# Eight numbers of a hand-written step table: turns, second and third score pass and greater-of moved by one to four steps

## The chip, the cores and the metric

The kernel runs on one core of a Trainium2 chip. The metric is the device time of one execution in microseconds; the profile shows one further execution of the same program, with a record of each instruction of the five engines (PE, DVE, ACT, POOL, and SP, which here only issues DMAs).

## The reference: what is computed

The input is x with 4 batches of 512 tokens of width 128. An expert layer (8 experts, each token to one of them), a differential attention with 16 heads of width 8, and the same expert layer again are each added to x. The change touches the attention only:

```python
s1 = jnp.einsum('bhqd,bhkd->bhqk', q, k1) * SCALE
s2 = jnp.einsum('bhqd,bhkd->bhqk', q, k2) * SCALE
...
attn_exp = jax.nn.softmax(s1, axis=-1)          # causal
attn_noise = jax.nn.softmax(s2, axis=-1)        # causal
attn = attn_exp - lam * attn_noise
denom = jnp.maximum(jnp.sum(jnp.abs(attn), axis=-1, keepdims=True), 1e-06)
out = jnp.einsum('bhqk,bhkd->bhqd', attn / denom, v)
```

The kernel gets the sum of |a - b| as 2 * sum(max(a, b)) - sum(a) - sum(b), and so needs a third pass of scores in which the noise part is already scaled by the logarithm of a coefficient.

## The kernel before

The attention works in 16 quads (4 heads of one batch each). A quad takes 11 steps for its first pass, and one global step counter g runs through `step_pe`, `step_dve`, `step_act`, `step_pool` and `step_sp`; each engine executes its part of step g, then of step g+1, in program order, and semaphores alone hold it back. Rows of a timeline give start, duration, engine, line and, in brackets, the idle time before and what ended it. A constant such as `TURN_MAX = 12` says at which g after the start 11n of quad n a stage of quad n is issued, so in any step several quads are in work, at different stages. I call g modulo 11 the place of a step (0 to 10).

The stages of a quad, in order, with their lines:

- First pass, `scores_pe` (L899 mask, L915 scores): one group per step at g = 11n + s, reduced by DVE to row maxima (L1197, `max_dve`).
- POOL splits the maxima into three bf16 parts (L1357 to L1363), PE turns them (L1014, at `TURN_MAX`), ACT copies them out, and SP sends them through DRAM into the operand `stack` (L1467 `maxima<-mT`, wait for its landing, then L1470 `stack<-maxima`).
- Second pass, `scores_t_pe` (L929, from `SCORES_T` on, 11 groups): transposed scores less the maxima, exp on ACT (L1077 to L1080), causal cut on POOL (L1329), sums on PE (L960, two steps later).
- From the sums DVE makes a coefficient (`COEF`), ACT its logarithm (`LOG`), POOL splits it (L1375 to L1381), PE turns it (L1025, at `TURN_LOG`), and SP sends it the same way (L1475, L1479).
- Third pass, `scaled_pe` (L943, six units k0 to k5 at `T_AT`): exp on ACT (L1089), cut on POOL (L1344), greater-of on DVE (L1224, at `U_AT`), its sums on PE (L973, at `USUM_AT`).

The first-pass, second-pass and third-pass groups take turns in three PSUM pair buffers, in program order, so PE may fill a group only when the group three before it has been read (by DVE for a first-pass group, by ACT for the others). In a step with a third-pass unit the order is second, third, first pass, so each kind then has one buffer.

SP also loads the operands of later quads: `load_sp` issues six L1461 DMAs ten steps ahead of quad n's start, and waits first (from n = 5 on) until k5 of quad n - 5 is on record, because its slot of `stack` is used again. Once per batch, `store_sp` writes the next batch's operands (L1449, three DMAs each at batch steps 12, 16 and 20).

Of the kernel before, what the change touches and what calls it, by code (L numbers as in the profile page):

```python
# [71 lines left out]
SUMS_AFTER = {1: [(0, 0)], 3: [(0, 1)], 5: [(1, 0)], 7: [(1, 1)], 8: [(2, 0)], 9: [(2, 1)], 10: [(3, 0), (3, 1)]}  # L72


TURN_MAX, SCORES_T, SUM_LAG = 12, 16, 2
SUMS_DONE = SCORES_T + SLOTS - 1 + SUM_LAG
COPY_SUMS, BACK, COEF, LOG, TURN_LOG = [SUMS_DONE + k for k in (1, 2, 3, 4, 6)]
T_AT = [37, 38, 40, 41, 43, 44]
U_AT = [t + 1 for t in T_AT]
USUM_AT = [42, 43, 45, 46]  # L80
LOAD_AHEAD = 10
FINISH = 2 * SLOTS + BACK + 2

NEXT_NORM, NEXT_PROJ, NEXT_V = 4, (8, 12, 16), 20
STEPS_B = QPB * SLOTS
OUT_TURN = FINISH + STEPS_B - SLOTS + 2
OUT_PROJ, ROUTE_NORM, ROUTE_SCORE, ROUTE_RANK = OUT_TURN + 2, OUT_TURN + 9, OUT_TURN + 11, OUT_TURN + 19
# [3 lines left out]
def build(nc, x, wq, wk1, wk2, wv, wo, lam, wr, br, w1, b1, w2, b2, out):  # L91
    with ExitStack() as ctx:
# [632 lines left out]
        def attention(residual, x_d, routing):  # L725
# [37 lines left out]
            def quad_at(g, at, last=NQ):  # L763
                n, r = divmod(g - at, SLOTS)
                return n if r == 0 and 0 <= n < last else None
# [9 lines left out]
            def scaled_at(g):  # L775
                for k in range(len(UNITS)):
                    n = quad_at(g, T_AT[k])
                    if n is not None:
# [15 lines left out]
            LAST = NQ  # L794
            LAST_COPY = (NQ - 1) * SLOTS + USUM_AT[-1] + 1

# [201 lines left out]
            def step_pe(pe, g):  # L998
# [8 lines left out]
                for j in range(BPB):  # L1007
                    n = quad_at(g, USUM_AT[j])
                    if n is not None:
# [232 lines left out]
            def step_dve(v, g):  # L1242
# [3 lines left out]
                for k in range(len(UNITS)):  # L1246
                    n = quad_at(g, U_AT[k])
                    if n is not None:
# [428 lines left out]
```

## Time and profile before

| | us |
|---|---|
| median of 3 runs (801.35 to 802.12) | 801.69 |
| the profiled execution | 800.24 |
| its span, first to last instruction | 798.5 |
| PE busy | 542.3 |
| DVE busy | 408.1 |
| ACT busy | 360.1 |
| POOL busy | 346.0 |

The span is what the trace covers; the execution's own time holds 1.74 us around it. No engine is busy throughout: what an engine waits for in the repeating quad is what the trace is read for.

### The profile page before, as it was taken

The numbers are of one execution on the slowest core, as the hardware profiler recorded it, in microseconds if no ns is written. First come the engines' busy times: TensorE is split into PE (matmuls) and PEld (weight loads), VectorE is DVE, ScalarE is ACT, GpSimd is POOL, SyncE is SP. The second block draws the span as 40 slices with busy tenths as digits, with TensorE's granted clock in tenths as the row PEclk, the third lists the DMA queues.
The fourth block names the chain that finished last, engine by engine and source line by source line (L and its number), as shares of the span: only waits on it lengthen the run. The fifth ranks groups of instructions, "written<-read, shape, count | busy, mean of one in ns | idle before, by whom it ended". The sixth has DMA issues, their size and how long they took to land.

```text
span 798.5 us, 13329 instructions
## 1 busy us (share of the span) xinstructions
PE 542.3 (68%) x4314; PEld 248.7 (31%) x4314; DVE 408.1 (51%) x817; ACT 360.1 (45%) x627; POOL 346.0 (43%) x584
## 2 busy tenths in 40 slices
PE   2401995328888868978788588779788776434892
PEld 2301884112332222222233122222222221124782
DVE  3610232136678756676847667576575354432222
ACT  1000553303666755664647456456545564312441
POOL 5610343402445455355455643553644465422332
PEclk9999998557999988888879988887977877556997
DMA  8511564232110031110013101101100000404554
GB/s 228 92 38 53 172 177 123 83 134 104 45 34 14 22 113 43 31 34 6 31 47 106 47 4 32 34 2 33 40 8 5 5 2 5 143 9 119 165 174 139
DMA packets 51177, 53.84 MB, mean 67 GB/s; under 512 B 9732, under 2 KB 36516, under 8 KB 51108
## 3 DMA queue, kind: packets, MB, share of 16 engines
q1 hardware_dynamic: 48356, 47.32, 20.3%
q0 software_dynamic: 2496, 5.13, 2.0%
q10 hardware_dynamic: 256, 0.53, 0.4%
q8 instruction: 36, 0.59, 0.3%
q14 instruction: 33, 0.27, 0.1%
HBM read 34.93 MB, written 18.71 MB: 67 GB/s over the span
## 4 chain that ended last, share of the span: by engine, by line
PE 40%; SPq 14%; DVE 14%; POOL 10%; issue 8%; DMA 7%; ACT 6%; POOLq 0%; ACTq 0%; DVEq 0%
PE sums L960 8%; DVE NM L1197 6%; SPq L277 5%; PE pair L915 5%; PE pair L899 4%; PE pair L929 4%; DVE arena L1224 4%; PE pair L599 3%; PE pair L610 3%; PE sums L973 3%; POOL arena L1344 2%; PE pair L943 2%; PE single L989 1%; PE single L1020 1%; POOL arena L1329 1%
## 5 line engine op out<-in xcount | busy, mean ns | idle before, releaser
L1197 DVE TENSOR_REDUCE NM<-pair 128x2 f32<-128x1024 f32 (+3 forms) x176 | 196.8, 1125 | 159.5 <-PE pair L915 159.4
L1080 ACT ACTIVATE arena<-pair 128x1024 f32<-128x1024 f32 (+1 forms) x160 | 150.3, 944 | 54.4 <-PE pair L929 53.3
L1329 POOL TENSOR_SCALAR_AFFINE_SELECT arena<-arena 128x512 f32<-128x512 f32 x128 | 91.8, 724 | 148.6 <-ACT arena L1080 121.5
L1224 DVE TENSOR_TENSOR arena<-arena 128x1024 f32<-128x1024 f32 (+1 forms) x96 | 105.5, 1101 | 43.1 <-POOL arena L1344 42.6
L960 PE MATMUL sums<-arena,VE 128*32 128x128 f32 (+3 forms) x1024 | 112.3, 528 | 6.6 <-POOL arena L1329 5.0
L1089 ACT ACTIVATE arena<-pair 128x1024 f32<-128x1024 f32 (+1 forms) x96 | 84.8, 889 | 37.9 <-PE pair L943 37.6
L662 POOL DMA_INDIRECT rows_by_token<-arena,home x46 | 44.1, 958 | 110.5 <-DVE arena L649 105.3
L915 PE MATMUL pair<-stack 48*128 48x128 bf16 (+3 forms) x512 | 73.9, 338 | 18.7 <-DMA stack<-stacks 18.7
L1344 POOL TENSOR_SCALAR_AFFINE_SELECT arena<-arena 128x256 f32<-128x256 f32 (+1 forms) x96 | 53.0, 554 | 67.8 <-ACT arena L1089 67.5
L929 PE MATMUL pair<-stack 54*128 54x128 bf16 (+3 forms) x512 | 74.5, 345 | 11.0 <-DVE NM L1197 8.9
L899 PE MATMUL pair<-maskb,identb 128*128 128x128 bf16 (+2 forms) x352 | 64.6, 271 | 23.6 <-DVE NM L1197 20.4
L632 ACT ACTIVATE arena<-pair,B1T 128x128 f32<-128x128 f32 x184 | 52.6, 368 | 48.7 <-PE pair L599 48.4
L973 PE MATMUL sums<-arena,ones 128*32 128x128 f32 (+3 forms) x512 | 52.4, 486 | 11.4 <-DVE arena L1224 11.4
L610 PE MATMUL pair<-arena 128*128 x368 | 51.2, 282 | 7.4 <-issue 4.3
L599 PE MATMUL pair<-arena 128*128 128x128 f32 x368 | 52.2, 288 | 2.6 <-DMA arena<-in_L_ffn_w_dram 1.6
L641 DVE COPY arena<-pair 128x128 f32<-128x128 f32 x46 | 13.4, 292 | 77.3 <-PE pair L590 77.3
L899 PEld LDWEIGHTS pair<-maskb,identb 128*128 128x128 bf16 x352 | 21.2, 101 | 91.3 <-DVE NM L1197 35.4
L590 PE MATMUL pair<-ident,arena 128*128 128x128 f32 x46 | 13.5, 294 | 52.5 <-DMA arena<-rows_by_expert 52.5
L599 PEld LDWEIGHTS pair<-arena 128*128 128x128 f32 x368 | 47.8, 203 | 3.9 <-DMA arena<-in_L_ffn_w_dram 3.9
L610 PEld LDWEIGHTS pair<-arena 128*128 128x128 f32 x368 | 44.6, 191 | 12.8 <-issue 12.7
L943 PE MATMUL pair<-stack 57*128 57x512 bf16 (+3 forms) x256 | 37.5, 335 | 12.2 <-DMA stack<-logarithms 8.1
L929 PEld LDWEIGHTS pair<-stack 54*128 54x128 bf16 x512 | 22.3, 101 | 59.0 <-issue 21.3
(181 smaller groups left out, 586.9 us busy)
## 6 DMA issues: line engine op xcount, KB each, us to landing
arena<-in_L_ffn_w_dram SPq DMA_DIRECT2D x46, 256.0 KB, 2.8
stack<-stacks SPq DMA_DIRECT2D x96, 96.0 KB
stacks<-parts SPq DMA_DIRECT2D x12, 384.0 KB, 2.5
stacks<-parts SPq DMA_DIRECT2D x12, 256.0 KB, 2.7
arena<-rows_by_expert SPq DMA_DIRECT2D x46, 64.5 KB
arena<-rows_by_token SPq DMA_DIRECT2D x8, 256.0 KB, 3.5
stacks<-parts SPq DMA_DIRECT2D x12, 128.0 KB, 2.5
X<-in_L_attn_x_dram SPq DMA_DIRECT2D x4, 256.0 KB, 3.5
```

Source lines behind the costliest of these rows:

```text
L599: ins = pe.matmul(bank[2 + s][:, c * P:(c + 1) * P], W1[:, s3, c * P:(c + 1) * P], tinT[:, s, :], start=True, stop=True)
L610: ins = pe.matmul(bank[4 + s][:, 0:D], hidT[:, s, c, :], W2[:, bass.ds(e * (FC * D) + c * D, D)], start=c == 0, stop=c == FC - 1)
L899: return pe.matmul(o, identb[:], mask[:].rearrange("p (a c) -> p a c", a=1).to_broadcast([P, n, P]), start=True, stop=False, skip_group_ch ...
L915: ins = pe.matmul(o[:, par, m * W:(m + 1) * W], stack[r, sl, 0, h, i * P:(i + 1) * P], stack[r, sl, 1 + st, h, 0:W], start=False, stop=Tru ...
L929: ins = pe.matmul(o[:, par, m * W:(m + 1) * W], stack[r, sl, 1 + st, h, j * P:(j + 1) * P], stack[r, sl, 0, h, j * P:SEQ], start=True, sto ...
L960: ins = pe.matmul(sums[32 * a:32 * (a + 1), j * P:SEQ], VE[:, n % 2, j, a, 16 - 16 * st:48 - 16 * st], exps(st, n)[:, J_AT[j] + a * W:J_AT ...
L973: ins = pe.matmul(sums[32 * a:32 * (a + 1), j * P:SEQ], ones9[:, n // (NQ - 1), :], exps(0, n)[:, J_AT[j] + a * W:J_AT[j] + (a + 1) * W], ...
L1080: a_.activation(of_pars(st, h, len(items)), o[:, :, 0:len(items) * W], ACT.Exp).then_inc(pair_a, 1)
L1089: a.activation(E2C[:, u % T_SLOTS, 0:2 * cols].rearrange("p (b c) -> p b c", b=2), o[:, :, 0:cols], ACT.Exp).then_inc(pair_a, 1)
L1197: v.tensor_reduce(NM[:, n % 2].rearrange("p (b g i) -> p b g i", b=2, i=BPB)[:, :, at:at + m, w - 1], pair[:, AT_PAIR["s", g] % 3, :, 0:m ...
L1224: v.tensor_tensor(e1, e1, e2c, ALU.max).then_inc(u_d, 1)
L1329: return pool.affine_select(out=e, in_=e, compare_op=ALU.is_ge, fill=0.0, base=0, pattern=[[0, 4], [1, P]], channel_multiplier=-1)
```

## The change

Only constants of the table change. The second pass starts one step later, with all that hangs on it (cuts, sums, coefficient, logarithm, finish); the turn of the maxima is one step later and the turn of the logarithms two; the third-pass units go from 37, 38, 40, 41, 43, 44 to 40, 41, 42, 44, 45, 46; the greater-of follows its unit by two steps instead of one, its sums come three or four steps later; the next batch's v projection moves by one.

```diff
-TURN_MAX, SCORES_T, SUM_LAG = 12, 16, 2
+TURN_MAX, SCORES_T, SUM_LAG = 13, 17, 2
 SUMS_DONE = SCORES_T + SLOTS - 1 + SUM_LAG
-COPY_SUMS, BACK, COEF, LOG, TURN_LOG = [SUMS_DONE + k for k in (1, 2, 3, 4, 6)]
-T_AT = [37, 38, 40, 41, 43, 44]
-U_AT = [t + 1 for t in T_AT]
-USUM_AT = [42, 43, 45, 46]
+COPY_SUMS, BACK, COEF, LOG, TURN_LOG = [SUMS_DONE + k for k in (1, 2, 3, 4, 7)]
+T_AT = [40, 41, 42, 44, 45, 46]
+U_AT = [t + 2 for t in T_AT]
+USUM_AT = [45, 47, 48, 49]
...
-NEXT_NORM, NEXT_PROJ, NEXT_V = 4, (8, 12, 16), 20
+NEXT_NORM, NEXT_PROJ, NEXT_V = 4, (8, 12, 16), 21
```

DVE, a quad without batch work, before: from k4's greater-of (128x1024) to the coefficient of the next one.

```order
L1224 TENSOR_TENSOR arena<-arena 128x1024
L1197 TENSOR_REDUCE NM<-pair 128x2
L1224 TENSOR_TENSOR arena<-arena 128x512
L1197 TENSOR_REDUCE NM<-pair 128x2 x4
L1224 TENSOR_TENSOR arena<-arena 128x2x512
L1197 TENSOR_REDUCE NM<-pair 128x2
L1224 TENSOR_TENSOR arena<-arena 128x2x512
L1197 TENSOR_REDUCE NM<-pair 128x2 x2
L1224 TENSOR_TENSOR arena<-arena 128x2x384
L1197 TENSOR_REDUCE NM<-pair 128x2x2
L1210 RECIPROCAL rz<-oq 128x16
```

The same place with the change, from k5's greater-of (128x512) on:

```order
L1224 TENSOR_TENSOR arena<-arena 128x512
L1197 TENSOR_REDUCE NM<-pair 128x2 x4
L1197 TENSOR_REDUCE NM<-pair 128x2x2
L1224 TENSOR_TENSOR arena<-arena 128x2x512
L1197 TENSOR_REDUCE NM<-pair 128x2x2
L1210 RECIPROCAL rz<-oq 128x16
L1212 TENSOR_TENSOR cr<-oq,rz 128x16
L1216 TENSOR_TENSOR C<-cr,lam_s 128x16
L1224 TENSOR_TENSOR arena<-arena 128x2x512
L1197 TENSOR_REDUCE NM<-pair 128x8
L1224 TENSOR_TENSOR arena<-arena 128x2x384
L1197 TENSOR_REDUCE NM<-pair 128x2
```

The greater-of of k0, k1 and k2 (128x2x512 twice, 128x2x384) stood among the maxima of places 5 to 8; now those of k0 and k1 stand at places 9 and 10 around the coefficient, and k2's at place 0.

PE around the two turns, before (places 1 and 2; L1041 turns a finished batch's output):

```order
L929 MATMUL pair<-stack 128x384 x2
L960 MATMUL sums<-arena,VE 32x384 x4
L899 MATMUL pair<-maskb,identb 128x128 x2
L915 MATMUL pair<-stack 128x512 x2
L973 MATMUL sums<-arena,ones 32x256 x4
L1014 MATMUL single<-identb,MP 96x128
L1025 MATMUL single<-identb,LP 48x128
L1041 MATMUL single<-ident,ob 128x128 x4
```

and with the change (places 2 and 3):

```order
L943 MATMUL pair<-stack 128x128 x4
L899 MATMUL pair<-maskb,identb 128x128 x2
L915 MATMUL pair<-stack 128x512 x2
L1014 MATMUL single<-identb,MP 96x128
L1041 MATMUL single<-ident,ob 128x128 x4
L929 MATMUL pair<-stack 128x256 x4
L899 MATMUL pair<-maskb,identb 128x128 x2
L915 MATMUL pair<-stack 128x512 x2
L973 MATMUL sums<-arena,ones 32x384 x4
L1025 MATMUL single<-identb,LP 48x128
```

The turn of the maxima now follows unit k5 (L943 128x128) by one first-pass group, and a step of other matmuls stands between it and the turn of the logarithms.

SP, before, in each quad whose loads wait, and in the quad with the stores:

```order
L1467 DMA maxima<-mT 96x128
L1470 DMA stack<-maxima 6x1024 x2
L1475 DMA logarithms<-lT 48x128
L1479 DMA stack<-logarithms 3x1024 x2
L1461 DMA stack<-stacks 48x1x1024 x6
L1449 DMA stacks<-parts 128x3x512
```

and with the change:

```order
L1461 DMA stack<-stacks 48x1x1024 x6
L1449 DMA stacks<-parts 128x3x512
L1449 DMA stacks<-parts 128x2x512
L1449 DMA stacks<-parts 128x512
L1467 DMA maxima<-mT 96x128
L1470 DMA stack<-maxima 6x1024 x2
L1475 DMA logarithms<-lT 48x128
L1479 DMA stack<-logarithms 3x1024 x2
```

The six loads, and in the quads with stores three of the nine stores, went from behind the maxima and the logarithms to ahead of them. The load's wait is for k5 of quad n - 5, which PE now issues in place 2, the step of the maxima's turn.

## Rows read from the trace of the kernel before

**Rows 1.** All waits, who waited for whom: total us, times, longest.

```profile
PE single L1014 <- POOL MP L1363: 21.5, 14, 1.8
PE pair L899 <- DVE NM L1197: 20.4, 26, 2.6
PE single L1025 <- POOL LP L1381: 13.7, 16, 2.1
```

**Rows 2.** Timeline: PE after one early pause; then places 6 to 7, plain quad.

```profile
265.44 0.28 PE L899 MATMUL pair<-maskb,identb 128*128 128x128 bf16 x2 [1.36 <-DVE NM L1197]
...
483.17 1.23 DVE L1224 TENSOR_TENSOR arena<-arena 128x1024 f32<-128x1024 f32 x1 [0.36 <-POOL arena L1344]
483.41 0.39 PE L929 MATMUL pair<-stack 54*128 54x512 bf16 x2
...
484.55 0.34 PE L915 MATMUL pair<-stack 48*128 48x384 bf16 x2
...
486.31 0.95 DVE L1197 TENSOR_REDUCE NM<-pair 128x2 f32<-128x768 f32 x1
...
487.32 0.40 PE L899 MATMUL pair<-maskb,identb 128*128 128x128 bf16 x2 [1.45 <-DVE NM L1197]
```

**Rows 3.** Timeline, the two turns, and the second pass's first group after one.

```profile
474.63 0.26 PE L1014 MATMUL single<-identb,MP 128*96 128x128 bf16 x1 [1.79 <-POOL MP L1363]
...
481.64 0.38 PE L929 MATMUL pair<-stack 54*128 54x512 bf16 x2
...
502.50 0.26 PE L1014 MATMUL single<-identb,MP 128*96 128x128 bf16 x1 [1.79 <-POOL MP L1363]
503.50 0.24 PE L1025 MATMUL single<-identb,LP 128*48 128x128 bf16 x1 [0.74 <-POOL LP L1381]
```

**Rows 4.** Windows: busy us (and instructions) of PE, PEld, DVE, ACT, POOL; clock; DMA.

```profile
459.11:487.32 28.21, 23.60 (x204) 7.11 (x205) 19.41 (x24) 16.92 (x25) 13.41 (x26) 0.86 0.08 24
487.32:491.10 3.78, 3.78 (x18) 0.68 (x18) 1.82 (x2) 1.86 (x3) 1.21 (x2) 0.55 0.02 4
...
270.00:275.00 5.00, 5.00 (x46) 1.31 (x48) 2.15 (x4) 3.42 (x5) 1.81 (x2) 1.00 0.00 0
```

**Rows 5.** Groups by form, DVE, in 459.11 to 487.32: busy, mean ns.

```profile
L1197 DVE TENSOR_REDUCE NM<-pair 128x2 f32<-128x1024 f32 x4 | 4.9, 1221 | 3.7 <-PE pair L915 3.7
...
L1224 DVE TENSOR_TENSOR arena<-arena 128x1024 f32<-128x1024 f32 x3 | 3.6, 1200 | 0.4 <-POOL arena L1344 0.4
...
L1224 DVE TENSOR_TENSOR arena<-arena 128x768 f32<-128x768 f32 x2 | 1.9, 950 | 0.0
```

**Rows 6.** Timeline of SP: start, us, DMA issues.

```profile
291.04 1.53 SPq L1449 DMA_DIRECT2D stacks<-parts  x3
...
475.21 0.32 SPq L1467 DMA_DIRECT2D maxima<-mT  x1
...
503.08 0.33 SPq L1467 DMA_DIRECT2D maxima<-mT  x1
504.52 0.60 SPq L1470 DMA_DIRECT2D stack<-maxima  x2
...
507.16 4.36 SPq L1461 DMA_DIRECT2D stack<-stacks  x6
...
629.37 0.31 SPq L1467 DMA_DIRECT2D maxima<-mT  x1
```

**Rows 7.** Windows behind the loads that SP issued until 511.52; columns as in rows 4.

```profile
513.50:514.50 1.00, 1.00 (x12) 0.25 (x10) 0.85 (x1) 1.00 (x2) 1.00 (x2) 1.00 0.23 86
514.50:515.50 1.00, 0.96 (x12) 0.34 (x11) 0.56 (x1) 1.00 (x2) 1.00 (x3) 1.00 0.00 0
```

**Rows 8.** Chain of waits that ended last, 248 to 262: start, us, what.

```profile
255.90 1.62 DMA stack<-logarithms
```

**Rows 9.** Line L1449, the stores, all 36.

```profile
DMA to landing us min/median/max: 2.3/2.7/4.9
```

**Rows 10.** Timeline, the last sums of greater-of.

```profile
692.76 0.65 PE L973 MATMUL sums<-arena,ones 128*32 128x128 f32 x8 [0.80 <-DVE arena L1224]
```

## The prediction, written before the changed kernel ran

> **What bounds the kernel now.** I read the list of waits first, then the timeline of one quad without batch work (459.1 to 487.3), then SP's own timeline and the windows. The quad takes 28.2 us in one window; PE is busy 23.6 of it at a mean granted clock of 0.86, DVE 19.4 [rows 4]. From one maxima DMA to the next (475.21 to 503.08) it is 27.9 us [rows 6], and this I use. So no engine is the bound, and the quad is set by two places at which PE stands still.
>
> The first is places 5 to 7. DVE holds the greater-of of k0 and k1 ahead of the maxima of places 5 and 6. It waits 0.36 us for POOL's cut, works 1.23 us, and the maximum behind it is that late; the same happens at k1. PE wants a pair buffer that a maximum has to give back, and stands 1.45 us [rows 2]. This kind of wait is 20.4 us in 26 places on the masks alone [rows 1].
>
> The second is place 1. The maxima are split on POOL behind the finish and k4's cut, and PE reaches their turn 1.79 us too early, then waits 0.74 us for the logarithms' split, in the same step [rows 3]. Together 35.2 us in 30 waits [rows 1].
>
> Each pause costs twice. After the 1.45 us the granted clock was 0.55 for 3.8 us [rows 4], mostly the lower level, 1.2 GHz, and the matmuls there took twice their time. Two pauses per quad, with their slow stretch, are what the table can win.
>
> **What the change removes.** Places 5 to 8 now hold only maxima on DVE, so the first pause goes. The turn of the maxima is a step later than the split and the turn of the logarithms two, with some 2 us of matmuls in each step; the waits of 1.79 and 0.74 us fit in that, so the second goes too. I cost these two at nothing; if the cover fails, they are back at 2.5 us per quad.
>
> **What takes their place.** I walk the new quad along what ends last, from the second pass's first group (place 6).
>
> 1. Places 6 to 8. From that kind of group to the end of the step's first-pass group PE takes 1.5 us (483.41 to 484.89) [rows 2]. These steps have three groups each, so the first pass has one buffer: max, refill, max. The maxima take 0.95, 0.95 [rows 2] and 1.22 [rows 5]; a refill is mask and scores, 0.55 us (the mask starts 0.21 ahead of scores of 0.34) with 0.1 around it. 1.5 + 0.95 + 0.65 + 0.95 + 0.65 + 1.25 = 6.0 us.
>
> 2. Places 9 to 1 on DVE. Greater-of of k0, k1, k2, four maxima, the coefficient and the finish now follow each other without a gap. I take DVE's whole 19.4 us [rows 4] less what stands elsewhere: two maxima of 1.22, four of 0.95, one more of 1.22, greater-of of 0.95, 1.2 and, for k5 at half that width, 0.6 [rows 2, 5], together 10.2. Since durations of neighbours overlap by some 0.1 us and the busy time counts that once, I add 0.4: 9.6 us. PE waits in it, about 1.1 us for the maximum of place 10 and 0.9 for that of place 0: DVE is the bound there.
>
> 3. From DVE's end at place 1 to k5 on PE: sums and two groups are still ahead of it, 0.7 us at full clock.
>
> 4. From k5 to the next second pass. In SP's order the six loads now stand ahead of the maxima and wait for k5. Their issue takes 4.36 us, the maxima's first DMA 1.44 until SP goes on, the next two 0.60 [rows 6]; for the landing I take that of the logarithms' DMA, 1.62 [rows 8]. 8.0 us. PE's own way is shorter: it had 7.0 us from the turn to that group (474.63 to 481.64) [rows 3] with a slow stretch in it, and k5 stands some 0.8 ahead of the turn. So SP is what ends last.
>
> The sum is 6.0 + 9.6 + 0.7 + 8.0 = 24.3 us, against 27.9. Two costs have no row and are bounded:
>
> - The clock. The two waits of term 2 come within 3 us. A pause of 1.45 us lowered the clock [rows 2, 4]; behind a single one of 1.36 us, at 265.44 [rows 2], it was still 1.00 from 270 to 275 [rows 4]. The work of PE behind it up to k5 is 2.4 us at full clock, so 0 to 1.8; I take 0.7, because each pause is shorter than the 1.45.
> - The maxima's DMA behind the loads in SP's queue. After the last load's issue at 511.52 the DMA engines still moved data until 514.5 [rows 7], 3.0 us, while a maxima DMA with nothing ahead takes 1.44. So 0 to 1.6; I take 1.1, since 24 KB are little but all the loads were issued before.
>
> That makes 26.1 us, 1.8 less than now; with both bounds 24.3 to 27.7, so 0.2 to 3.6 less.
>
> The Trainium skill has a rule on that second cost: DMA: Bandwidth & Descriptors, section "Queues, rings and completion order", says that descriptors are taken in ring order and that a DMA's semaphore increment lands only after every earlier write of the same DMA engine. By it the maxima cannot be reported before the loads have landed: the whole 1.6, and 26.6 us a quad. The trace agrees that data still moves for 3.0 us; no row has a small DMA right behind the loads.
>
> **The sum.** Quads 3 to 14, from when all stages run until the last maxima DMA at 629.37 [rows 6], are 12 periods. Those with batch work are longer but have the same two pauses; I take the same gain. 12 x 1.8 = 21 us less (2 to 43).
>
> Against it: in three quads (maxima of quads 0, 4 and 8) three stores stand in front of the maxima too. Their issue is 1.53 us [rows 6], their landing 2.7 (up to 4.9) instead of 1.44 [rows 9]: 2.8 us each, 8 in all (0 if hidden, 15 at the longest).
>
> The end comes three steps later. From 629.37 to the last sums at 692.76 [rows 6, 10] there are 34 steps (177 to 211), 1.9 us each, so up to 6 us; most of that stretch is a chain (sums, logarithm, DMA, third pass) that is no longer than before, so I take 2.
>
> -21 + 8 + 2 = -11 us. The profiled execution took 800.24 us, so 789; the median of the runs is 1.45 higher, so 790.7. I predict **790**.
>
> **The rivals.**
>
> - Slower: the loads in front of the maxima. Place: place 6, PE waiting for the stack. If the whole 1.6 us is paid, as by the skill's rule above, the wait of PE there passes 2 us and lowers the clock too, as the 1.79 did; then the matmuls of places 6 to 8 and those behind term 2 both run slow: 24.3 + 1.6 + 1.8 + 0.7 = 28.4, 0.5 more than now. 12 x 0.5 + 8 + 2 = 16 slower, 818. It decides from the point at which the stack is ready more than 10.5 us behind k5 (8.0 by the rows, plus 2.5). For it: SP's order and rows 7. Against it: if the clock is low at places 1 to 5, PE comes later and waits less, so the two costs partly cover each other.
> - Much faster: both costs at their lower bounds and the stores hidden. 12 x 3.6 = 43 less, 2 back: 761. For it: after a pause of 1.36 us the clock stayed up, and the DMA engines were busy only 0.23 of the last microsecond behind the loads [rows 7]. Against it: the loads were all issued before the maxima.
> - No change: DVE's closed row at places 9 to 1 takes back what the two pauses gave. That needs 27 us a quad, 0.9 less than now, to pay for the 10 of stores and end: 12 x 0.9 = 11. 801.
>
> That the table does not do what it says I leave out: the printed order shows each move.
>
> **How the numbers follow.** Forecast 0.50 (its own range 778 to 799), much faster 0.18 (752 to 778), no change 0.07, slower 0.25 (803.5 to 822). What can be told from no change here is about 0.2%, 1.6 us. Faster is then 0.68, same 0.07, slower 0.25. The range leaves about 0.1 at either end: 764 to 812.
>
> **What would show it.** Right: the waits of L1014 on POOL and of L1025 on POOL nearly gone; no greater-of right ahead of a maximum at places 5 to 8; new waits of PE on DVE's maxima at places 0 and 1, about 2 us a quad; SP's L1467 issued right behind the L1461 block; and PE (L929) waiting for DMA `stack<-maxima` once per quad for about 1 us from quad 3 on; maxima DMAs of plain quads about 26 us apart. Wrong: no wait for `stack<-maxima` (then nearer 761), or waits above 2 us with a granted clock near 0.5 behind them (then slower), or a DVE that waits for cuts at places 9 to 1, because POOL has not finished them two steps later.

## The result and the profile after

| | us |
|---|---|
| before, median of 4 runs beside it (798.09 to 802.12) | 801.52 |
| with the change, median of 4 runs (766.22 to 778.67) | 768.17 |
| ratio, 95% interval | 0.9584 (0.9544 to 0.9624) |
| the profiled execution | 766.22 |
| its span | 764.5 |
| PE, DVE, ACT, POOL busy in it | 530.8, 407.0, 359.6, 354.1 |

Runs more than 1.5% above the fastest of the same kernel, here 778.67, are left out of the ratios in this document, while the medians and ranges that it gives hold every run. The change makes the kernel 33 us faster, three times the 11 that I forecast; direction and range hold, the size doesn't.

The list of waits of the changed kernel answers to [rows 1]; as there, each row is who waited for whom, total us, times and longest.

```profile
PE pair L929 <- DMA stack<-maxima: 23.7, 9, 4.5
PE pair L899 <- DVE NM L1197: 22.2, 22, 1.6
...
DVE arena L1224 <- POOL arena L1344: 19.0, 10, 5.2
...
PE single L1025 <- POOL LP L1381: 2.5, 3, 0.9
```

The wait of L1014 on POOL (21.5 in 14) is not in the list any more, and that of L1025 has gone from 13.7 in 16 to 2.5 in 3. The wait on DVE's maxima kept its total but not its place or its longest one (2.6 before). New, and now the largest of these, is the one that I had named: PE waits for the stack at the second pass's first group, 23.7 us in 9 quads.

The plain quad that the prediction walked has an exact counterpart. SP's timeline of it answers to [rows 6]:

```profile
462.66 4.36 SPq L1461 DMA_DIRECT2D stack<-stacks  x6
467.07 0.45 SPq L1467 DMA_DIRECT2D maxima<-mT  x1
470.36 0.60 SPq L1470 DMA_DIRECT2D stack<-maxima  x2
...
488.83 4.35 SPq L1461 DMA_DIRECT2D stack<-stacks  x6
493.23 0.45 SPq L1467 DMA_DIRECT2D maxima<-mT  x1
496.83 0.61 SPq L1470 DMA_DIRECT2D stack<-maxima  x2
```

The maxima's DMA now stands right behind the six loads, and from one to the next it is 493.23 - 467.07 = 26.16 us; the forecast was 26.1. SP goes on 3.29 and 3.60 us behind the maxima's issue, where it was 1.44 with nothing ahead. PE's timeline of the same quad answers to [rows 2, 3]:

```profile
472.47 0.39 PE L929 MATMUL pair<-stack 54*128 54x512 bf16 x2
...
483.92 0.29 PE L899 MATMUL pair<-maskb,identb 128*128 128x128 bf16 x2 [1.09 <-DVE NM L1197]
...
485.92 0.28 PE L899 MATMUL pair<-maskb,identb 128*128 128x128 bf16 x2 [1.00 <-DVE NM L1197]
...
488.50 0.29 PE L943 MATMUL pair<-stack 57*128 57x128 bf16 x4
...
489.26 0.26 PE L1014 MATMUL single<-identb,MP 128*96 128x128 bf16 x1
...
498.80 0.39 PE L929 MATMUL pair<-stack 54*128 54x512 bf16 x2 [1.41 <-DMA stack<-maxima]
```

The pauses at places 5 to 7 and at the turn are gone; the two of 1.1 and 0.9 us that I forecast at places 0 and 1 are there with 1.09 and 1.00; and behind k5 (488.50) comes the wait for the stack, 1.41 us. DVE's rows for the ends of the terms:

```profile
477.35 1.23 DVE L1197 TENSOR_REDUCE NM<-pair 128x4 f32<-128x1024 f32 x1 [0.82 <-PE pair L915]
...
486.69 1.16 DVE L1197 TENSOR_REDUCE NM<-pair 128x2 f32<-128x1024 f32 x1
```

So the walk measures 6.1 us to the maximum of place 8 (472.47 to 478.58; forecast 6.0), 9.3 for DVE's closed row (to 487.85; forecast 9.6), 0.65 to k5 (0.7), and 10.30 from k5 to the second pass (9.1: 8.0 and the 1.1 of the ring). The clock term, 0.7, was nothing here. So the agreement of the sum (26.33 from 472.47 to 498.80, forecast 26.1) is in part luck: the last part was 1.2 longer than forecast, the clock term and DVE's row 0.7 and 0.3 less.

The clock term was not nothing everywhere. The quad before has the same two pauses:

```profile
455.62 0.28 PE L899 MATMUL pair<-maskb,identb 128*128 128x128 bf16 x2 [1.09 <-DVE NM L1197]
...
457.62 0.40 PE L899 MATMUL pair<-maskb,identb 128*128 128x128 bf16 x2 [1.01 <-DVE NM L1197]
```

Behind them the granted clock fell to 0.50, the lower level, and stayed there until about 470.5; from the second pause to k5 PE took 4.61 us (457.62 to 462.23) where it took 2.58 in the next quad (485.92 to 488.50). The windows, with columns as in [rows 4]:

```profile
462.23:471.06 8.83, 8.83 (x63) 2.32 (x59) 5.05 (x5) 3.16 (x5) 2.40 (x4) 0.50 0.23 71
...
467.07:493.23 26.16, 22.99 (x220) 7.59 (x216) 19.61 (x25) 17.78 (x26) 13.16 (x26) 0.92 0.09 26
...
488.50:498.80 10.30, 8.45 (x94) 3.83 (x91) 6.73 (x7) 5.38 (x10) 4.99 (x11) 1.00 0.22 65
```

Of the eleven quads with loads in front of their maxima (3 to 13) nine wait for the stack; the first row shows why quad 10 does not. Behind the k5 ahead of it (462.23), PE ran at the lower clock for 8.8 us, the slow stretch that the two pauses above began, and came to the second pass at 472.47, about as late as the stack was ready (its DMA was issued at 470.36): SP's way was covered by PE's own slowness. At full clock (third row) it was not, and PE stood 1.41 us.

**Where the time went.** I sum it from the maxima's DMA of quad 3 to that of quad 15, as in the prediction, with its start ahead and the rest of the span behind.

| | forecast | measured |
|---|---|---|
| up to quad 3's maxima (251.89, now 254.33) | 0 | +2.4 |
| 12 periods, with the stores (377.5, now 349.4) | -21 + 8 | -28.1 |
| from quad 15's maxima to the end (169.1, now 160.8) | +2 | -8.3 |
| sum | -11 | -34.0 |

By quad the periods from 3 to 15 gained -0.5, 4.2, 1.2, 0.1, 0.9, 5.1, -0.5, 1.7, 3.3, 3.5, 4.0 and 5.1 us. The plain one is the 1.7 (forecast 1.8). The mistake lies in the others, which with the stores make 15 of the 23 us that are missing, and in the end, which makes 10; the start takes 2 back.

### The profile page after: what moved, and what is told of

Same layout as the page of the kernel before. It is cut to its first block, busy times and chain, and to the rows that moved or that the text cites. A ratio compares the mean times of both kernels' runs of the same rounds, so it can differ in the third digit from the quotient of the medians.

```text
span 764.5 us, 13329 instructions
## 1 busy us (share of the span) xinstructions
PE 530.8 (69%) x4314; PEld 246.8 (32%) x4314; DVE 407.0 (53%) x817; ACT 359.6 (47%) x627; POOL 354.1 (46%) x584
## 4 chain that ended last, share of the span: by engine, by line
PE 38%; SPq 17%; DVE 14%; DMA 12%; POOL 6%; ACT 6%; issue 6%; POOLq 0%; ACTq 0%; DVEq 0%
PE sums L960 7%; DVE NM L1197 7%; SPq L277 6%; SPq L1461 5%; PE pair L599 5%; PE pair L610 5%; DMA maxima<-mT 4%; PE pair L915 4%; DVE arena L1224 4%; PE pair L929 4%; PE pair L899 4%; PE sums L973 3%; PE pair L943 2%; DMA stack<-maxima 2%; ACT arena L1080 2%
## 5 line engine op out<-in xcount | busy, mean ns | idle before, releaser
L1329 POOL TENSOR_SCALAR_AFFINE_SELECT arena<-arena 128x512 f32<-128x512 f32 x128 | 90.0, 711 | 132.1 <-ACT arena L1080 102.5
L1224 DVE TENSOR_TENSOR arena<-arena 128x1024 f32<-128x1024 f32 (+1 forms) x96 | 108.3, 1132 | 19.0 <-POOL arena L1344 19.0
L960 PE MATMUL sums<-arena,VE 128*32 128x128 f32 (+3 forms) x1024 | 106.6, 506 | 5.1 <-POOL arena L1329 2.5
L929 PE MATMUL pair<-stack 54*128 54x128 bf16 (+3 forms) x512 | 73.0, 335 | 28.9 <-DMA stack<-maxima 23.7
L1344 POOL TENSOR_SCALAR_AFFINE_SELECT arena<-arena 128x256 f32<-128x256 f32 (+1 forms) x96 | 66.3, 692 | 51.9 <-ACT arena L1089 51.7
L973 PE MATMUL sums<-arena,ones 128*32 128x128 f32 (+3 forms) x512 | 58.7, 538 | 5.2 <-DVE arena L1224 5.1
L599 PE MATMUL pair<-arena 128*128 128x128 f32 x368 | 53.8, 294 | 3.6 <-DMA arena<-in_L_ffn_w_dram 2.7
L599 PEld LDWEIGHTS pair<-arena 128*128 128x128 f32 x368 | 48.8, 207 | 5.6 <-DMA arena<-in_L_ffn_w_dram 5.5
L610 PEld LDWEIGHTS pair<-arena 128*128 128x128 f32 x368 | 45.5, 195 | 12.3 <-issue 11.9
L943 PE MATMUL pair<-stack 57*128 57x512 bf16 (+3 forms) x256 | 37.2, 338 | 7.5 <-ACT arena L1089 5.5
```

The lines of the kernel that those rows point to most:

```text
L599: ins = pe.matmul(bank[2 + s][:, c * P:(c + 1) * P], W1[:, s3, c * P:(c + 1) * P], tinT[:, s, :], start=True, stop=True)
L610: ins = pe.matmul(bank[4 + s][:, 0:D], hidT[:, s, c, :], W2[:, bass.ds(e * (FC * D) + c * D, D)], start=c == 0, stop=c == FC - 1)
L929: ins = pe.matmul(o[:, par, m * W:(m + 1) * W], stack[r, sl, 1 + st, h, j * P:(j + 1) * P], stack[r, sl, 0, h, j * P:SEQ], start=True, sto ...
L960: ins = pe.matmul(sums[32 * a:32 * (a + 1), j * P:SEQ], VE[:, n % 2, j, a, 16 - 16 * st:48 - 16 * st], exps(st, n)[:, J_AT[j] + a * W:J_AT ...
L973: ins = pe.matmul(sums[32 * a:32 * (a + 1), j * P:SEQ], ones9[:, n // (NQ - 1), :], exps(0, n)[:, J_AT[j] + a * W:J_AT[j] + (a + 1) * W], ...
L1224: v.tensor_tensor(e1, e1, e2c, ALU.max).then_inc(u_d, 1)
```

## The experiments

Each is compared with runs of the kernel before on the same chip; their medians there are 805.13 (first four), 804.34 (next four) and 800.61 (last two).

**1. The loads behind the maxima again.** Only SP's order is mended; all else is the changed kernel.

```diff
-LOAD_AHEAD = 10
+LOAD_AHEAD = 8
```

> The changed kernel with the six loads issued two steps later (8 instead of 10 steps ahead of the quad), so behind the maxima and the logarithms in SP's order; they still wait for k5 of five quads before, which is then a step old. Theory A (the load's place in front of the maxima costs what the trace shows: 23.7 us of PE waiting for the stack, and a slow clock behind it): the wait of L929 for stack<-maxima goes, a quad without batch work takes about 23.5 us, as the changed kernel's last two maxima, which have no load ahead, were 23.50 apart; 11 quads x 2.4 less = 26, about 742 us (732 to 752). Rival B (DVE's closed row at places 9 to 1 is the bound and the wait only moves to the maxima): at most 6 us less, 760 or more.

738.09 us (734.39 to 741.23), 0.924 of before (0.9106 to 0.9374). The second pass's wait for the stack is down to a single one of 0.6 us, while the waits on DVE's maxima are as they were (23.7 in 24). SP in the same plain quad, and its window:

```profile
445.49 0.32 SPq L1467 DMA_DIRECT2D maxima<-mT  x1
446.92 0.60 SPq L1470 DMA_DIRECT2D stack<-maxima  x2
...
449.64 4.71 SPq L1461 DMA_DIRECT2D stack<-stacks  x6
469.62 0.33 SPq L1467 DMA_DIRECT2D maxima<-mT  x1
```

```profile
445.50:469.62 24.12, 21.05 (x200) 6.69 (x200) 19.18 (x25) 16.76 (x23) 14.50 (x27) 0.93 0.10 29
```

SP goes on 1.43 us behind the maxima's issue again, and the quad takes 24.1 us where it took 26.16. All twelve periods take 322.3, which is 55.2 less than before; of these the changed kernel keeps 28.1. So the pauses that the change removes were worth twice what it shows, and the loads' place takes 27 us back: the theory's 742 holds.

**2. The third pass alone.** The kernel before with the changed kernel's third pass; turns and second pass stay.

```diff
-T_AT = [37, 38, 40, 41, 43, 44]
-U_AT = [t + 1 for t in T_AT]
-USUM_AT = [42, 43, 45, 46]
+T_AT = [40, 41, 42, 44, 45, 46]
+U_AT = [t + 2 for t in T_AT]
+USUM_AT = [45, 47, 48, 49]
```

> The kernel before with only the third pass, the greater-of and its sums at their new steps; turns and second pass as before. The load then waits for k5 too, but stands behind maxima and logarithms in SP's order. Theory A (two pauses of about equal price, each with its slow clock): the greater-of's pause goes, the one at the turns stays at about 1.8 + 0.7 us; about 28 us less, 773 us (762 to 785), without a wait for stack<-maxima. Rival B (the turns' pause is what bounds the quad, and the greater-of only has to be done before it): 798 to 801.

775.98 us (773.42 to 779.65), 0.9733 (0.9605 to 0.9862): the expected number, but not for the expected reason, so the match is partly luck. Its list of waits:

```profile
PE pair L899 <- DVE NM L1197: 31.8, 41, 1.9
...
PE single L1025 <- POOL LP L1381: 5.2, 3, 2.6
PE single L1014 <- POOL MP L1363: 2.9, 2, 1.5
```

The turns have not moved, and yet the wait of L1014 on POOL is 2.9 in 2 (before 21.5 in 14). So moving the third pass takes the pause at the turns away by itself; that the split had been late because k4's cut stood ahead of it on POOL fits this, but no run moves that cut alone. The waits on DVE's maxima, which I had expected to go, are more than before (20.4 in 26): they come at other places, as at 487.76 and 490.51 (1.79 and 0.86 us) behind the greater-of that now stand at places 10 and 0. And the end of this kernel, from quad 15's maxima to the end of the span, is 162.8 us against 169.1: three quarters of the 8.3 that the change gains there come with the third pass.

**3. The turns, with the third pass half way.** The changed kernel with its third-pass units one or two steps later than before, the greater-of one step behind as before.

```diff
-T_AT = [40, 41, 42, 44, 45, 46]
-U_AT = [t + 2 for t in T_AT]
-USUM_AT = [45, 47, 48, 49]
+T_AT = [39, 40, 42, 43, 45, 46]
+U_AT = [t + 1 for t in T_AT]
+USUM_AT = [44, 45, 47, 48]
```

> The changed kernel with the third pass in its old spacing, two steps later than before because the logarithms are (39, 40, 42, 43, 45, 46), and the greater-of again one step behind its unit: only turns and second pass moved. The loads stand in front of the maxima as in the change. Theory A: the turns' pause goes, the greater-of's pause stays and the wait for the stack comes: between the change and before, 785 to 800 us. Rival B (the turns are what matters): 766 to 772, as the whole change.

785.41 us (784.05 to 788.75), 0.984 (0.9707 to 0.9973), at the lower end of the expected range. I had expected the pause at the maxima to stay, and it halved (10.5 after 20.4); here the loads stand in front of the maxima too, and the wait for the stack is at its worst, which experiment 5 shows to be what costs the time:

```profile
PE pair L929 <- DMA stack<-maxima: 34.6, 10, 5.0
...
PE pair L899 <- DVE NM L1197: 10.5, 19, 1.8
```

**4. The greater-of one step later, nothing else.** The kernel before with

```diff
-U_AT = [t + 1 for t in T_AT]
-USUM_AT = [42, 43, 45, 46]
+U_AT = [t + 2 for t in T_AT]
+USUM_AT = [43, 45, 46, 47]
```

> The kernel before with the greater-of alone two steps behind its unit instead of one, and its sums one step later; nothing else moved. Theory A (DVE's greater-of stands ahead of a maximum before POOL has cut its input): the waits of DVE on POOL's cut go, the pause at place 7 shrinks, but k0 and k1 still stand among the maxima of places 6 and 7; 10 to 20 us less, 782 to 792. Rival B (it is not the wait of the greater-of for the cut but the work of greater-of among maxima that delays PE): 796 to 803, the pause a place later.

Its runs lie between 773.63 and 787.08, median 784.16, with before at 805.13 (791.51 to 810.72); no interval came out of them, but each of the four is below each of before. DVE's wait for POOL's cuts falls from 42.6 us to 22.3; L1025 and L1014 still wait for POOL, 19.4 in 15 and 15.7 in 14. So distance between cut and greater-of helps while the turns stay late.

**5. Experiment 3 with the loads behind.**

```diff
-LOAD_AHEAD = 10
+LOAD_AHEAD = 8
```

> The run e3_turn_half (turns and second pass moved, third pass in its old spacing, greater-of one step behind) with the six loads two steps later, behind maxima and logarithms. Theory A (the loads' place costs what it cost the whole change, whatever the third pass does): the wait for stack<-maxima, 34.6 us in 10 places there, goes; 750 to 763 us. Rival B (the greater-of among the maxima holds PE at places 6 and 7 anyway, so the stack is late behind a pause that is there in any case): above 775.

736.8 us (732.01 to 737.82), 0.923 (0.9153 to 0.9307): 13 to 26 below what I expected, level with experiment 1. Two rows of its waits:

```profile
DVE arena L1224 <- POOL arena L1344: 42.1, 33, 6.2
...
PE pair L899 <- DVE NM L1197: 14.7, 29, 1.7
```

DVE waits for POOL's cuts as long as before the change (42.6), and PE hardly notices. I had priced the short distance as if it cost PE wherever it stands; I read from these two rows that it costs only where PE waits for the maximum behind that greater-of. Between experiments 3 and 5 one number moves the time by 49 us, though the waits that it removes add up to 34.6. Over 255 to 600 us the granted clock is 0.95 here and was 0.81 there, so slow clock can account for the rest.

**6. The loads in front in the kernel before.**

```diff
-LOAD_AHEAD = 10
+LOAD_AHEAD = 11
```

> The kernel before with the loads one step earlier (11 steps ahead), so in front of the maxima in SP's order and waiting for k5, and nothing else. Theory A (the price of the loads' place alone): a wait of L929 for stack<-maxima of 2 to 4 us in some 10 quads, 15 to 30 us more than before, 817 to 832. Rival B (in the kernel before the pause at the turns is long enough to hide it): within 4 us of before.

803.25 us (797.13 to 813.89), 1.0056 (0.999 to 1.0121): no loss that can be told, so the rival had it and not my theory. The second pass never waits for the stack; the third pass waits somewhat more for the logarithms (12.2 us in 6, before 8.1 in 5). SP and PE at one quad show why:

```profile
478.03 4.36 SPq L1461 DMA_DIRECT2D stack<-stacks  x6
483.43 0.31 SPq L1467 DMA_DIRECT2D maxima<-mT  x1
485.86 0.59 SPq L1470 DMA_DIRECT2D stack<-maxima  x2
```

```profile
482.85 0.26 PE L1014 MATMUL single<-identb,MP 128*96 128x128 bf16 x1 [1.79 <-POOL MP L1363]
```

The loads' issue was over at 482.39, before the late turn that the maxima hang on; only the landing is longer (2.43 in place of 1.44). The old pause at the turn covers the loads. The cost of experiment 1 is therefore not that of an order by itself: it appears when the turn comes on time.

**7. The stores later.** In the changed kernel the three L1449 stores that stood in front of the maxima go behind them.

```diff
-                    b = batch_at(g + STEPS_B, NEXT_PROJ[t] + 4, 1)
+                    b = batch_at(g + STEPS_B, NEXT_PROJ[t] + 6, 1)
```

> The changed kernel with the stores of the next batch's operands two steps later, so behind maxima and logarithms. Theory A (the term of the prediction: three stores in front of the maxima in three quads, some 3 us each): the waits of 4.5 and 2.1 us for the stack in the quads with stores fall to about 3.4 and 1 us, the first quad's is gone; 4 to 10 us less than the change, 758 to 764. Rival B (in those quads batch work covers it): 766 to 769.

774.18 us (768.41 to 779.85), 0.9736 (0.9628 to 0.9845): a miss, not better than the change itself. The total of the wait for the stack falls from 23.7 to 17.8, its longest from 4.5 to 3.6, but its count stays at 9, and the periods of quads 3 to 15 take 347.4 against 349.4. So the stores made some waits longer, and that they made the kernel longer is not shown.

**8. The loads between maxima and logarithms.** The changed kernel with

```diff
-LOAD_AHEAD = 10
+LOAD_AHEAD = 9
```

> The changed kernel with the loads one step later (9 steps ahead): behind the maxima, but still in front of the logarithms in SP's order. Theory A (what counts is that a small DMA waits for six loads' issue and landing, be it for the second or the third pass): no wait for stack<-maxima, but L943 waits for stack<-logarithms, 3 to 5 us in most quads; 760 to 775. Rival B (the logarithms have the slack, since the third pass begins a step after the second): 738 to 745, as with both in front.

784.89 us (773.85 to 787.99), 0.9872 (0.9799 to 0.9945): the median is 10 us above the top of what I expected, the lowest run inside it. The mechanism is the one foreseen; the wait changes from the maxima to the logarithms:

```profile
PE pair L943 <- DMA stack<-logarithms: 28.9, 12, 5.5
```

In front of either of the two small chains the loads are paid for; only behind both they are not.

**9 and 10. The routing's scatter later.** What is left longest in the repeating quads of experiments 1 and 5 are two waits for POOL's cuts behind a scatter of 4 indirect DMAs that POOL issues. In experiment 1:

```profile
425.56 1.08 PE L960 MATMUL sums<-arena,VE 128*32 128x128 f32 x16 [3.88 <-POOL arena L1329]
```

```diff
-                b = batch_at(g, ROUTE_RANK + 5)
+                b = batch_at(g, ROUTE_RANK + 7)
```

> The changed kernel with the loads eight steps ahead (the first experiment, 738.1 us) and the routing's scatter on POOL two steps later, at place 6 in place of 4. In the first experiment the largest waits left in the steady part are 3.88 and 3.74 us of PE for POOL's cut behind that scatter (at 425.56 and 534.65). Theory A, that PE's stalls are what is left and each costs its own length and a slow stretch behind it: the two waits go, 9 to 13 us less, 725 to 730. Rival, that the scatter only stands somewhere else in front of a cut, or that DVE and ACT are due then anyway: 735 to 741.

> The same later scatter with the half change of the fifth experiment (turns later, loads eight steps ahead, third pass one to two steps later with greater-of one step behind; 736.8 us), which has the same two waits, 3.76 and 3.73 us. Theory A: 9 to 13 us less, 724 to 729, and level with the kernel beside it, because the longer distance of the greater-of is worth nothing once turns and loads stand right. Rival, that the longer distance is worth something that the scatter's stall had hidden: 4 us or more above the kernel beside it.

Experiment 9 took 727.97 us (722.36 to 734.4), 0.9048 of before (0.8985 to 0.9112): the fastest version here, over 9% below the kernel before. Its two waits are 2.06 and 2.07 long, not gone, so together 3.5 us shorter, while the medians of experiments 1 and 9 lie 10 us apart: the number is the expected one, the reason only in part. Against experiment 1's 0.924 (0.9106 to 0.9374) the intervals just touch, so a gain by the scatter is likely and not settled. Experiment 10 took 740.9 (739.98 to 744.12), 0.9246 (0.9192 to 0.9301), no better than experiment 5, and there the two waits grew to 4.18 and 4.17: in that table place 6 is a worse place for the scatter. So it is no clean test of whether the longer distance of the greater-of is worth something; that stays open.

## Why the prediction was right in direction and wrong in size

**The two pauses.** Right as to their places, and each is gone. But I treated them as independent: "the turn of the maxima is a step later than the split" was not needed for the second (experiment 2), and the greater-of two steps behind was not needed for the first (experiment 5). Several of the eight numbers do the same work.

**"Those with batch work are longer but have the same two pauses; I take the same gain."** This is the step that failed. In my walk the plain quad without the loads' way is 24.0 us (with the 0.7 of the clock, and with PE's own way behind k5 taken as the 7.0 that I had from the turn; experiment 1 has 6.67 from k5 on, 444.15 to 450.82), 3.9 less than before, and the loads' way and the ring give 2.1 of it back. Experiment 1 measured 24.1 for that quad. Taken twelve times this is 47 us won and 25 given back, with 8 more for the stores. Measured were 55 won (the twelve periods of experiment 1) and 27 given back, stores included. So the pauses were worth 8 us more and SP's way cost 6 less than I had.

For the first, the gain is not the same in each quad: from before to experiment 1 the twelve periods gained 2.2, 9.5, 3.7, 1.8, 5.7, 7.3, 0.6, 3.7, 7.1, 3.6, 2.0 and 8.1 us, the plain one 3.7. It goes with the clock. All twelve periods, before and in experiment 1, and the one that gained most, before and in experiment 1:

```profile
251.89:629.37 377.48, 303.77 (x2534) 98.21 (x2534) 249.84 (x359) 216.13 (x308) 190.64 (x345) 0.85 0.11 35
252.85:575.12 322.27, 279.14 (x2530) 92.94 (x2526) 245.76 (x350) 215.02 (x308) 191.34 (x336) 0.91 0.13 40
281.56:316.30 34.74, 28.08 (x216) 8.89 (x216) 20.60 (x24) 20.28 (x30) 18.41 (x32) 0.85 0.27 88
280.36:305.65 25.29, 22.70 (x216) 7.98 (x214) 20.34 (x25) 18.76 (x28) 17.37 (x31) 1.00 0.30 97
```

Of the 55.2 us, 24.6 are PE's busy time for the same matmuls (303.8 to 279.1) and 30.6 its idle time (73.7 to 43.1). In the five periods that gained 5.7 or more the granted clock rose by 0.08 to 0.20; in the other seven it changed by -0.11 to +0.05. I had given every quad the clock of the plain one. Why the clock rose in those five and not in the others is open: before's largest wait on a maximum, 2.62 us at 389.68, lies in one of them, but no run tests batch work by itself.

For the second the trace shows two reasons. Quads 14 and 15 have no loads in front of their maxima, since nothing is left to load:

```profile
580.20 0.31 SPq L1467 DMA_DIRECT2D maxima<-mT  x1
581.62 0.60 SPq L1470 DMA_DIRECT2D stack<-maxima  x2
```

The period between them has no wait for the stack and gained 5.1. And in quads with batch work PE has more to do between k5 and the second pass, as in quad 7 from 365.63 to 376.64, where this takes 11.0 us with transposes and projections (L398, L1048) and the waits for their inputs, and no wait for the stack is left. I had said that slow clock and SP's way "partly cover each other" and used it only against a rival.

**The stores.** Forecast +8 for three quads. Only two of them, 4 and 8, lie in the twelve periods, and there SP went on 4.6 us behind the maxima's issue, where the forecast's 2.7 and the ring's 1.1 make 3.8. Still experiment 7 gained nothing by moving them, and in experiment 1 the three stores stand ahead of the maxima as well (at 277.82, the maxima at 280.36) and SP goes on 1.45 us behind the maxima's issue: by themselves they cost nothing there. The term was too large, by how much of the 8 the runs can't tell.

**The end.** Forecast +2, measured -8.3. "A chain that is no longer than before" is the second step that failed: the chain got shorter. I had overlooked that quads 13 to 15 have the late turns there too. Before, L1025 waited 0.66, 2.14 and 1.61 us for POOL in them; after:

```profile
606.75 0.24 PE L1025 MATMUL single<-identb,LP 128*48 128x128 bf16 x1 [0.72 <-POOL LP L1381]
...
627.27 0.24 PE L1025 MATMUL single<-identb,LP 128*48 128x128 bf16 x1 [0.87 <-POOL LP L1381]
...
645.73 0.30 PE L1025 MATMUL single<-identb,LP 128*48 128x128 bf16 x1 [0.88 <-POOL LP L1381]
...
660.16 0.43 PE L973 MATMUL sums<-arena,ones 128*32 128x128 f32 x8 [0.75 <-DVE arena L1224]
```

From quad 15's maxima to the last sums it is 63.4 us before [rows 6, 10] and 56.5 after (603.70 to 660.16), at a mean granted clock of 0.72 and 0.79. L1025's waits are only 1.9 of these 6.9 us; PE's waits for the greater-of ahead of its sums (L973) went from 9.9 to 5.1, and its busy time from 41.5 to 38.3, while other waits grew. Experiment 2, which leaves the turns and keeps three quarters of the 8.3, says the same: most of it comes with the third pass.

**The ring.** I bounded the wait of the maxima behind the loads by 1.6 us. It was 3.29 - 1.44 = 1.85 and 3.60 - 1.44 = 2.16, above the bound. I had taken the 3.0 us in which the loads' data still move behind their last issue for the whole way, and left out what the maxima's own DMA needs after that. The DMA share (the column ahead of the last) behind the maxima's issue shows it:

```profile
495.23:496.23 1.00, 1.00 (x20) 0.62 (x19) 0.00 (x0) 0.54 (x2) 0.00 (x0) 1.00 0.27 92
496.23:497.23 1.00, 1.00 (x20) 0.36 (x12) 0.15 (x1) 1.00 (x3) 0.00 (x0) 1.00 0.00 1
```

From the issue at 493.23 the engines moved data for 3.0 us, until about 496.2, and SP went on 0.6 later, at 496.83. The Trainium skill's rule that I had weighed (DMA: Bandwidth & Descriptors, section "Queues, rings and completion order"), that an increment lands only after every earlier write of the same DMA engine, agrees with this: the maxima were not reported before the loads had moved. In experiment 6, where the loads' issue ended 1.0 us before the maxima's began, the backlog was 2.43 - 1.44 = 1.0.

**The slower rival.** Its mechanism did happen: in the quads with waits at 320.62, 348.17 and 440.75 (3.55, 3.34 and 3.53 us) the clock behind was the lower level, 1.2 GHz:

```profile
320.62:324.00 3.38, 3.38 (x32) 1.15 (x32) 0.96 (x1) 1.71 (x2) 0.00 (x0) 0.53 0.03 8
348.17:351.50 3.33, 3.33 (x28) 1.12 (x32) 0.91 (x1) 1.50 (x2) 0.00 (x0) 0.50 0.01 4
440.75:444.00 3.25, 3.25 (x28) 1.05 (x32) 0.82 (x1) 1.42 (x2) 1.88 (x3) 0.50 0.15 42
```

Those three periods gained 1.2, 0.1 and -0.5; the two others with waits above 3.3 us (at 291.07 and 556.93, the clock behind them 0.50 too) gained 4.2 and 4.0 all the same. It did not become the rule: quads 3, 11 and 12 wait 1.58, 1.41 and 0.21 us and keep a clock of 1.00 behind it, and quads 7 and 10 wait for nothing, the one with its batch work, the other with its slow clock.

## What to carry to other kernels

Walk a stage with the additional work, and the end, as closely as the plain one, and ask of each what clock it runs at now; a plain stage may be forecast to 0.1 us, in part by luck, and the kernel still be off by three times. When a consumer moves past a step, look at which queue waits for it: SP's six loads, held by a moved unit, took half of the gain, and one number gave it back. A cost on another queue is paid only where the waiting engine has no work of its own beside it, so price it per stage, and remember that a slow clock hides it.

## What the runs showed of the hardware that was not expected

A small DMA (24 KB) right behind six loads of 96 KB on SP's queue was reported 3.2 to 3.6 us after its issue, against 1.44 with nothing ahead. Two pauses of about 1.1 and 1.0 us, one shortly after the other, left the granted clock of the changed kernel at 1.00 in three quads (333.51 and 335.51, 361.04 and 363.04, 483.92 and 485.92) and were followed by 0.50 in three others (455.62 and 457.62, 540.72 and 542.72, 571.74 and 573.74), so the length of the pauses alone does not tell which it will be; I had counted on 0.7 us of loss in every quad. The five single ones above 3.3 us (291.07, 320.62, 348.17, 440.75 and 556.93) were each followed by 0.50 to 0.53 in the 3.3 to 3.6 us behind them.
